# Two-expert routing: expert results scattered to the tokens' places, experts unrolled, combine on plain blocks

### What is the reference?

```python
logits = jax.nn.relu(x @ rw1 + rb1) @ rw2 + rb2
vals, ids = jax.lax.top_k(logits, K)
probs = jax.nn.softmax(vals, axis=-1)
...
pos = jnp.cumsum(m, axis=0) - 1
keep = (pos_tok < CAP).astype(x.dtype)
pos_c = jnp.clip(pos_tok, 0, CAP - 1)
disp = jnp.zeros((E, CAP, Cx), x.dtype).at[ids_f, pos_c].add(xr * keep[:, None])
h = jax.nn.relu(jnp.einsum('enc,ech->enh', disp, ew1) + eb1[:, None, :])
eo = jnp.einsum('enh,ehc->enc', h, ew2) + eb2[:, None, :]
y = eo[ids_f, pos_c] * (probs_f * keep)[:, None]
return y.reshape(Bx, Tx, K, Cx).sum(axis=2)
```

### What does the change do?

- A new table `who` in DRAM holds, for each row of `disp`, the place of its token in a new array `slot` (the place is choice times 4096, plus the token's number). It is first filled with a number out of bounds; then the routing scatters the places as it scatters the token rows, 64 more indirect DMAs of 4 bytes per row.
- `slot` (8 MB) is filled with zeros in the grouped attention, 1 MB with each batch.
- The weights of expert 0 are loaded at the start of layer 1's attention.
- The eight experts are unrolled in one block. Each result tile is scattered from SBUF into `slot` by `who`, right after it is made; `eo` in DRAM and its gather are gone. An expert's rows are laid out over the partitions with 8 rows together.
- The combination is in the same block. It reads `slot` in plain blocks, two of 512 KB for each batch, after all scatters have landed.

```diff
@@ grouped attention
+                sp.wait_ge(blank, 1)
+                sp.dma_start(d["who"].rearrange("(p r) a -> p (r a)", p=P), nobody[:, :]).then_inc(blanked, 16)
...
+                    sp.dma_start(d["slot"].rearrange("(b p r) c -> b p r c", b=B, p=P)[b], zeros[:, None, :].to_broadcast([P, 2 * T // P, C]))\
+                        .then_inc(blanked, 16)
                     store(b, 0)
...
@@ layer1_attention
+                for o, i in first.loads:
+                    sp.dma_start(o, i).then_inc(first.loaded, 16)
...
+                        for j in range(NT):
+                            t = NT * b + j
+                            pool.indirect_dma_start(d["who"][:, :], bass.IndirectOffsetOnAxis(put[:, c, t:t + 1], 0), val[:, c, t:t + 1], None,
+                                                    bounds_check=NE * CAP - 1, oob_is_err=False).then_inc(told, 16)
...
+                pool.wait_ge(told, 32 * NTILE)
...
@@ expert_layers
-        with nc.Fori(0, NE // TURN) as group:
-            with nc.Block() as block:
...
+        blocks = [(e, r) for e in range(NE) for r in range(2)]
...
+                def load(e):
+                    m = e % 2
+                    if e >= 2:
+                        sp.wait_ge(eo_ready, ROWS_E * (e - 1))
+                        sp.wait_ge(to_ready, e - 1)
+                    sp.dma_start(xd[:, m], d["disp"].rearrange("(e p t) c -> e p t c", e=NE, p=P)[e]).then_inc(x_in[m], 16)
+                    sp.dma_start(who[:, m], d["who"].rearrange("(e p t) a -> e p (t a)", e=NE, p=P)[e]).then_inc(x_in[m], 16)
+                    if e:
+                        sp.dma_start(W1[m][:, :, :], d["ew1"][e].rearrange("(c p) n -> p c n", p=P)).then_inc(w_in[m], 16)
...
+                sp.dma_start(ident[:, :], d["ident"]).then_inc(id_in, 16)
+                load(0)
+                load(1)
+                for b in range(B):
+                    sp.dma_start(h[:, NT * b:NT * b + NT, :], d["h3"][b].rearrange("(t p) c -> p t c", p=P)).then_inc(h_in, 16)
+                for e in range(2, NE):
+                    load(e)
+                for m in range(2):
+                    sp.wait_ge(sent[m], 16 * ROWS_E * (NE // 2))
+                for b in range(B):
+                    for c in range(2):
+                        sp.dma_start(y[:, c, NT * b:NT * b + NT, :], d["slot"].rearrange("(c b t p) n -> c b p t n", c=2, b=B, p=P)[c, b])\
+                            .then_inc(y_in[b], 16)
...
             @block.gpsimd
             def _(pool):
-                for t in range(NTILE):
-                    for c in range(2):
-                        pool.indirect_dma_start(y[:, c, t, :], None, d["eo"][:, :],
-                                                bass.IndirectOffsetOnAxis(get[:, c, t:t + 1], 0)).then_inc(got[t // NT], 16)
+                for e in range(NE):
+                    pool.wait_ge(to_ready, e + 1)
+                    for t in range(ROWS_E):
+                        pool.wait_ge(eo_ready, ROWS_E * e + t + 1)
+                        pool.indirect_dma_start(d["slot"][:, :], bass.IndirectOffsetOnAxis(to[:, e % 2, t:t + 1], 0), eo[:, e % 2, t, :], None,
+                                                bounds_check=2 * B * T - 1, oob_is_err=False).then_inc(sent[e % 2], 16)
...
                 for b in range(B):
-                    dve.wait_ge(got[b], 32 * NT)
+                    dve.wait_ge(y_in[b], 32)
```

More of the change, by code:

```diff
@@ L1502, in grouped_attention @@
         og = s.sb("og4", [P, NW, C])
+        zeros = s.sb("zeros4", [P, C])
+        nobody = s.sb("nobody4", [P, NE * CAP // P])
+        blank, blanked = s.sem("blank_ready4"), s.sem("slots_blanked4")
         psS = s.ps("psS4", [P, 2, 512])
@@ L1831, in _ @@
                 sp.wait_ge(stored, 16 * NT * B)
+                sp.wait_ge(blanked, 16 * (B + 1))
             @block.vector
@@ L1835, in _ @@
                 order = Chain(dve, dve_order)
+                nc.vector.memset(zeros[:, :], 0.0)
+                nc.vector.memset(nobody[:, :], float(2 * B * T)).then_inc(blank, 1)
                 def counts(b):
@@ L2038, in merge_streams, with layer1_attention @@
             del due[k]
-def layer1_attention(nc, d, put, get, dlt, keep):
+def layer1_attention(nc, d, put, val, dlt, keep, first):
     HG = 4
@@ L2078, in layer1_attention @@
         rank = s.sb("rank5", [P, NE])
+        iota = s.sb("iota5", [P, NTILE])
+        place = s.sb("place5", [P, 1])
+        told = s.sem("told_5")
         msum = s.sb("msum5", [P, NE])
@@ L2115, in layer1_attention @@
         turned, turned_ready, made, made_ready = [s.sem(n + "_5") for n in ("turned", "turned_ready", "made", "made_ready")]
-        REST_ALL = 16 * 11
+        REST_ALL = 16 * 12
         names = ("h_in", "mv_ready", "sd_ready", "xn_ready", "xt_psum", "xt_ready", "u_psum", "u_ready", "diag_psum", "mask_done",
@@ L2167, in _ @@
                              (rw2[:, :, 0:NE], d["rw2"].rearrange("(c p) n -> p c n", p=P)), (rb2[:, :], d["rb2"].partition_broadcast(P)),
-                             (tri[:, :], d["tri"]), (rank[:, :], d["rank"])):
+                             (tri[:, :], d["tri"]), (rank[:, :], d["rank"]), (iota[:, :], d["iota"][:, 0:NTILE])):
                     sp.dma_start(o, i).then_inc(rest_in, 16)
+                for o, i in first.loads:
+                    sp.dma_start(o, i).then_inc(first.loaded, 16)
                 sp.wait_ge(w_in, 16 * 7)
@@ L2288, in batch @@
                     dve.wait_ge(rest_in, REST_ALL)
+                    if turn == 0 and k == 0:
+                        order.step(nc.vector.tensor_reduce(place[:, :], tri[:, :], AX.X, ALU.add))
+                        order.step(nc.vector.tensor_scalar(iota[:, :], iota[:, :], float(P), None, ALU.mult))
+                        order.step(nc.vector.tensor_scalar(iota[:, :], iota[:, :], place[:, 0:1], float(P - 1), ALU.subtract, ALU.add))
+                        nc.vector.tensor_copy(val[:, 0, :], iota[:, :])
+                        nc.vector.tensor_scalar(val[:, 1, :], iota[:, :], float(B * T), None, ALU.add)
                     dve.wait_ge(w.diag_psum, past.diag_psum + 1)
@@ L2368, in batch @@
                         order.step(nc.vector.tensor_tensor(row[:, :], row[:, :], fl[:, :], ALU.add))
-                        order.step(nc.vector.tensor_copy(get[:, c, own], row[:, :]))
                         order.step(nc.vector.tensor_scalar(fl[:, :], keep[:, c, own], -float(2 * NE * CAP), float(2 * NE * CAP), ALU.mult, ALU.add))
@@ L2585, in _, with __init__ @@
                 merge_streams(batch, when)
+class First:
+    def __init__(self, nc, d, s):
+        self.w1 = s.sb("w1_first", [P, 2, HID])
+        self.w2 = s.sb("w2_first", [P, HC, C])
+        self.b1 = s.sb("b1_first", [P, HC])
+        self.b2 = s.sb("b2_first", [P, C])
+        self.loaded = nc.alloc_semaphore("first_loaded")
+        self.loads = [(self.w1[:, :, :], d["ew1"][0].rearrange("(c p) n -> p c n", p=P)), (self.b1[:, :], d["eb1"][0]),
+                      (self.w2[:, :, :], d["ew2"][0].rearrange("(c p) n -> p c n", p=P)), (self.b2[:, :], d["eb2"][0:1].to_broadcast([P, C]))]
 def experts(nc, d):
@@ L2591, in experts, with expert_layers @@
         put = so.sb("put", [P, 2, NTILE], I32)
-        get = so.sb("get", [P, 2, NTILE], I32)
+        val = so.sb("val", [P, 2, NTILE])
         dlt = so.sb("dlt", [P, NTILE])
         keep = so.sb("keep", [P, 2, NTILE])
[L2595 to L2603, removed]
+        first = First(nc, d, so)
+        layer1_attention(nc, d, put, val, dlt, keep, first)
+        expert_layers(nc, d, dlt, keep, first)
+def expert_layers(nc, d, dlt, keep, first):
     with Scope(nc) as s:
@@ L2606, in expert_layers @@
         xd = s.sb("xd7", [P, 2, ROWS_E, C])
[L2607 to L2610, removed]
+        W1 = [first.w1, s.sb("w1_7", [P, 2, HID])]
+        W2 = [first.w2, s.sb("w2_7", [P, HC, C])]
+        B1 = [first.b1, s.sb("b1_7", [P, HC])]
+        B2 = [first.b2, s.sb("b2_7", [P, C])]
         xT = s.sb("xT7", [P, 2, 2, 512])
@@ L2613, in expert_layers @@
         eo = s.sb("eo7", [P, 2, ROWS_E, C])
+        who = s.sb("who7", [P, 2, ROWS_E])
+        to = s.sb("to7", [P, 2, ROWS_E], I32)
+        h = s.sb("h8", [P, NTILE, C])
+        y = s.sb("y8", [P, 2, NTILE, C])
+        ex = s.sb("ex8", [P, NTILE])
+        sum_ = s.sb("sum8", [P, NTILE])
+        prob = s.sb("prob8", [P, 2, NTILE])
         psA = s.ps("psA7", [P, 4, 512])
@@ L2616, in expert_layers, with weights @@
         psO = s.ps("psO7", [P, 2, 512])
-        w_in = s.sem("w_in7")
-        names = ("in0", "in1", "xt_psum", "xt_ready", "hid_psum", "hid_ready", "eo_psum", "eo_ready", "stored0", "stored1")
+        names = ("id_in", "xt_psum", "xt_ready", "hid_psum", "hid_ready", "eo_psum", "eo_ready", "to_ready", "h_in", "ex_ready",
+                 "summed", "stored", "dve_order")
         S = {n: s.sem(n + "_7") for n in names}
```

(128 more changed lines are left out.)

### What does the profiler show before the change?

How to read it: one execution, slowest core, us unless ns; L and a number is a source line. 1 busy time by engine, 2 the same in 40 slices (tenths; PEclk the granted TensorE clock), 3 DMA queues, 4 the chain that set the end, 5 groups by cost and what they waited for, 6 DMA issues and landing times. The chain is left out here.

```text
span 3720.0 us, 59005 instructions
## 1 busy us (share of the span) xinstructions
PE 3266.2 (88%) x22219; PEld 2131.1 (57%) x22219; DVE 1749.5 (47%) x5007; ACT 1635.7 (44%) x3844; POOL 417.8 (11%) x448
## 2 busy tenths in 40 slices
PE   2888898969999999989999999996999985997990
PEld 1756566646666666655666666654555542665660
DVE  3766657556666668734554455542434340000002
ACT  1646354437667665535554554542342421221210
POOL 4120202021111212100000000000001010000006
PEclk9999998989999999999999999998999997998995
DMA  6010110032212122140000000002000002112206
GB/s 237 23 33 23 33 32 25 20 107 49 56 50 52 46 51 53 44 119 28 27 28 14 27 28 28 18 17 61 29 29 18 18 12 72 47 58 83 93 23 180
DMA packets 151096, 185.09 MB, mean 50 GB/s; under 512 B 27345, under 2 KB 123644, under 8 KB 149792
## 3 DMA queue, kind: packets, MB, share of 16 engines
q1 hardware_dynamic: 143136, 166.55, 14.8%
q0 software_dynamic: 7680, 14.75, 1.4%
HBM read 92.34 MB, written 54.69 MB: 40 GB/s over the span
## 5 line engine op out<-in xcount | busy, mean ns | idle before, releaser
L1289 ACT ACTIVATE E<-sm,nm 128x256 f32<-128x256 f32 (+1 forms) x512 | 240.3, 473 | 247.8 <-DVE nm L1227 247.5
L2716 DVE TENSOR_TENSOR eo<-psO,b 128x256 f32<-128x256 f32 x64 | 27.2, 425 | 491.9 <-PE psO L2686 491.9
L1374 PE MATMUL psR<-zT,wqk 128*128 128x512 f32 x512 | 248.8, 610 | 1.8 <-ACTq L1270 1.8
L2705 ACT ACTIVATE hT<-psA,b 128x512 f32<-128x512 f32 x128 | 88.0, 687 | 332.8 <-PE psA L2675 332.8
L2675 PE MATMUL psA<-xT,w 128*128 128x512 f32 x512 | 226.9, 602 | 1.4 <-ACT xT L2697 1.4
L2252 POOL DMA_INDIRECT disp_dram<-x,put x64 | 63.5, 992 | 1461.8 <-DVE put L2372 1391.8
L2686 PE MATMUL psO<-w,hT 128*128 128x256 f32 x1024 | 225.3, 381 | 1.6 <-ACT hT L2705 1.6
L2686 PEld LDWEIGHTS psO<-w,hT 128*128 128x128 f32 x1024 | 193.2, 190 | 30.8 <-ACT hT L2705 3.2
L606 ACT ACTIVATE E<-psA 128x1024 f32<-128x1024 f32 x176 | 179.1, 1026 | 72.1 <-PE psA L727 34.4
L1227 DVE CUSTOM_DVE_ANT_0 sm<-psS,mask 128x256 f32<-128x256 f32 (+1 forms) x512 | 169.6, 387 | 64.9 <-PE psS L1391 42.9
L1584 PE MATMUL psR<-uT,wkv 128*128 128x384 f32 x512 | 188.1, 496 | 2.4 <-ACT wkv L1744 2.4
(11 more groups left out here) (389 smaller groups left out, 6776.2 us busy)
## 6 DMA issues: line engine op xcount, KB each, us to landing
qk<-rot SPq DMA_DIRECT2D x512, 64.0 KB, 2.0
w<-ew_dram SPq DMA_DIRECT2D x16, 1024.0 KB, 8.9
h<-h_dram SPq DMA_DIRECT2D x24, 512.0 KB, 4.4
disp_dram<-blank SPq DMA_DIRECT2D x4, 2048.0 KB, 15.4
x<-x_dram SPq DMA_DIRECT2D x16, 512.0 KB, 4.4
xd<-disp_dram SPq DMA_DIRECT2D x8, 1024.0 KB, 5.4
eo_dram<-eo SPq DMA_DIRECT2D x8, 1024.0 KB, 6.6
h_dram<-h_emb SPq DMA_DIRECT2D x8, 512.0 KB, 5.8
```

The costliest lines, as they stand in the source:

```text
L1289: last = nc.scalar.activation(E[:, k, q, 2 * P - w:], sm[:, k, q, 2 * P - w:], ACT.Exp, bias=nm[:, k, q:q + 1], scale=-1.0, accum_out=rs[: ...
L1374: last = nc.tensor.matmul(ps, w, zT[:, b % 2, c, :], start=(c == 0), stop=(c == 1))
```

### How fast was the old version?

| what | value |
|---|---|
| median of 3 runs | 3727.25 us (3727.02 to 3728.79) |
| profiled execution, its own time | 3721.77 us |
| profiled execution, span | 3720.0 us |
| TensorE busy | 3266.2 us, 88% |
| VectorE busy | 1749.5 us, 47% |
| ScalarE busy | 1635.7 us, 44% |
| GpSimd busy | 417.8 us, 11% |
| granted TensorE clock, mean | 0.95 |

### What did the forecast say?

TensorE was taken as the limit while the experts run, with time to gain at the loop's turn and behind the last expert. Terms: -53 - 22 + 1.5 + 2.5 + 1 = -70 us, giving 3657 us, range 3642 to 3675.

### What happened to the run time?

Change in run time: -2.2%.

The median fell from 3727.14 us (3726.22 to 3728.79, 4 runs) to 3643.16 us (3642.47 to 3643.83, 4 runs): ratio 0.9778, 95% interval 0.9766 to 0.979, 84 us. The forecast was 3657 us with a range of 3642 to 3675 us.

What follows compares the result with a forecast made beforehand.

Steps and rivals of the forecast that it cites:

- The end: Behind the last expert: 45 us against 98 us filled by 64 gathers issued one by one, 53 us saved.
- The rate: DMA in the final block reads and stores: 363 GB/s, the average in a slice of the loop's turn.
- the last scatter with its landing: Behind the last expert row: only the last scatter to the tokens' places stays, about 5 us with its landing.
- the transfers with first latency and close: At the end: 8.4 MB read and 4.2 MB stored, 35 us, plus 5 us for first latency and close.
- the prediction's sum by transfers: At the end: time summed from 8.4 MB of plain block reads and 4.2 MB of stores, 35 us.
- The loop's turn: Between experts 3 and 4: TensorE's 19.2 us idle and slow first work go when unrolled, about 22 us saved.
- The entry: Before the experts: eight table scatters add 10 us, a shorter wait saves 8 to 9, net cost about 1.5 us.
- Early weights: Loading expert 0's weights early delays the attention's start by an estimated 2 to 3 us.
- Costs elsewhere: Outside the experts: early weights 2.5 us and blanking 1 us in the prediction's sum.
- The blanking: Blanking 8.4 MB in an earlier stage, where the DMA engines are mostly idle, costs about 1 us.
- what was feared on the slow side: Slow table scatters, or blanking delaying eight batches 10 us each and half-rate reads (+35 us): near 3775 us; slower 0.03.

### Why was the prediction right about where the time lies, and 14 us too high?

The forecast was 70 us less, the medians differ by 84 us. The measured 3643.16 us lie 1.2 us above the lower end of the range of 3642 to 3675 us. Every term missed to the same side, so that the time fell inside the range is in part luck.

The main cause of the gain: the 64 indirect DMAs of the results no longer stand behind the last expert. GpSimd needs about 1.28 us for each, whichever way the rows go. Before, it issued 64 gathers when TensorE had nothing left to do, and the end took 97.9 us; now it issues the scatters while TensorE works, and one of them is left, so the end takes 41.5 us. Two runs show it. With half of the gathers left out of an unrolled kernel, its end fell from 98.4 to 62.2 us. With the changed kernel's last 16 scatters held until the last row was made, it rose by 19.3 us, which is 15 times 1.285 us, although the rows were still read in plain blocks. The rest of the gain, 24 us, comes from unrolling: with that alone the kernel took 3702.8 us against 3724.5 us, and the stretch from the first transposes to the last row 463.6 us against 487.3 us.

**The end, forecast 45 us for 98 (53 us saved); measured 41.5 us (56.4 saved).** The mechanism was right. One reading was too coarse: the 98 us of the old end were said to be filled by the 64 gathers, but 6.8 us passed ahead of the first one (the last store, its landing, a barrier), 80.6 us from the first issue to the last, and 10.6 us behind it. The rate was right on the whole: the prediction took 363 GB/s, the average of a 15.5 us slice of another stage, and the trace after shows 381 and 375 GB/s in the first two full slices of the block reads, then 345 to 352 GB/s, and 380 to 390 GB/s while the output is stored. Which slices are reads and which stores is worked out from the bytes, 8.4 MB and then 4.2 MB. The change also moved the load of `h` (4.2 MB) from the end into the experts' time; at these rates that would be 11 to 12 us of transfers, an estimate, and no run puts it back. The oversized terms are the small ones: the last scatter with its landing was set at 5 us and took 3.5 us, and the transfers with first latency and close were set at 40 us and took 38.1 us from the first read's issue to the end. The Trainium skill, in "DMA: Bandwidth & Descriptors", section "Bandwidth", gives a core about 358 GB/s when both cores that share the memory's bandwidth stream, and 425 GB/s as measured for 16 MB with one core alone. Here one core runs: the stores, at up to 390 GB/s, and the loads at the old loop's turn, at up to 444 GB/s in half a microsecond, lie above the first figure and do not disagree with the second; why the block reads stayed at 345 to 352 GB/s no run shows.

**What paces the new end: transfers, not VectorE.** The chain of waits after the change shows VectorE's products back to back, 26 us of them. With 24 of the 64 products left out the span was 3640.9 us against 3640.7 us, so they cost nothing. They fill the time in which 12.6 MB pass; the prediction's sum by transfers was the right one, and the chain alone would have misled.

**The loop's turn, forecast 22 us; measured 23.7 us.** From the start of expert 3's last output matmuls to the end of expert 4's first matmul block it took 51.8 us before and 27.7 us after, 24.1 us less. Of these, 19.2 us are idle time and 2.2 us the slower matmul block (15.89 us up to its successor instead of 13.73 us). The other 2.8 us are the transposes and the copy behind them, 2.6 us, and 0.2 us by which consecutive warm blocks overlap. The forecast had counted 1 us for the transposes, as if their warm time remained, and nothing for the copy; after the change they cost nothing, as they stand where TensorE had waited 0.78 us for ScalarE at the end of the turn. Expert 0's first block, in turn, took 19.2 us with its transposes instead of 18.8 us, which leaves 23.7 us. The granted clock was 0.88 in the 100 us with the turn and 1.00 in the 100 us on either side. Behind the idle time it was 0.50, the level of 1.2 GHz, for the transposes and the first 3.4 us of matmuls, and then rose to 1.00, 2.4 GHz; after the change the matmul block of expert 4 takes its warm 13.90 us.

**The entry, forecast +1.5 us; measured -1.0 us.** This is a step with the wrong sign. The forecast set 10 us for eight table scatters against 8 to 9 us for a shorter wait. The table cost 10.3 us as read from the trace, eight issues of 1.285 us: without its last eight scatters the kernel took 3631.4 us, 11.7 us less, and 11.2 us of that in the entry. The last batch's second row scatter also came 1.9 us later than its place. But from the end of GpSimd's last issue to the first transposes only 10.1 us were left of 23.2 us, 13.1 us saved: 7.0 us between the load of expert 0's rows and the transposes, 2.5 us of a barrier with a wait for the identity matrix, and 3.6 us between the last scatter and the stage's first load. The forecast had not counted the last of these. How much of the 7.0 us comes from no longer waiting for the weights and how much from reading an expert's rows in pieces of 8 KB is not separated by a run; the rows' median time to landing fell only from 5.4 to 4.8 us. Early weights saved a further 4.1 us for the first matmuls, behind this stretch, shown by loading them late. What shortened the 3.6 us stays open: it was 7.8 us in the three profiled kernels that gather (the one before, the one only unrolled, the one with half of the gathers) and 4.2 us after the change, and 3.5 us when token rows came last, so the landing of rows isn't it.

**Costs elsewhere, forecast 3.5 us; measured under 0.5 us between the two traces.** Early weights were to delay layer 1's attention by 2 to 3 us. TensorE's wait there was 9.31 us after and 9.44 us before: they queue while TensorE prepares its matrices. The blanking was to cost 1 us; the grouped attention took 861.4 us with it and 861.3 us without. This is the term that was wrong in kind: transfers were priced by their length, in stretches where nothing waited for them. Nor did anything come of what was feared on the slow side: the table scatters cost 1.28 us each like the others, the blanking lengthened its stage by no more than 0.2 us, and the block reads kept their rate.

The sum: 2.5 us of the 14 us come from the entry, 3 us from the costs elsewhere, 3.4 us from the end and 1.7 us from the turn, 10.7 us together. The other 3 us lie in no stretch that the change touches: between two executions, unchanged stages differ by more than that, and the profiled execution of before was 5.4 us quicker than its median. So the gain is known to some 3 us only: it is 81 or 84 us, by which set of executions of the kernel before is taken.

### What carries over to other kernels?

Indirect DMAs are paid by the piece on the engine that issues them, here 1.28 us for 128 rows, of 4 bytes or of 1 KB. If a result must be rearranged, look for the side of the exchange on which that engine has time: scatter as rows are made, behind a busy TensorE, rather than gather when all is done. Send the index along with the data to make that possible, and count the index's own DMAs where they stand in front of a stage. Before shortening an engine that the chain of waits names, look at whether the DMA engines are full in the same stretch.

### What was not expected of the hardware?

- An indirect DMA of 128 rows costs GpSimd 0.98 us plus 0.30 us with rows of 4 bytes and with rows of 1 KB alike. The Trainium skill, in "DMA: Bandwidth & Descriptors", section "Anatomy of one DMA", says that the fixed part of a DMA from setup to completion, about 2.0 us, doesn't scale with the bytes. This trace agrees as far as it goes: the issuing takes the same with either size, and the scatters of 1 KB rows landed in 2.1 us at the median.
- In one stretch with full DMA engines, loads from DRAM ran at 345 to 352 GB/s for most of it, and stores to DRAM at 380 to 390 GB/s. That is no rule for loads and stores: at the loop's turn of the kernel before, loads ran at 358 to 444 GB/s in most slices of half a microsecond. What sets the rate is open.
- Stages without any change took up to 7 us longer or shorter from one execution to the next: the first transposes of the experts came at 3134.8 us in one kernel and at 3141.6 us in another that is the same up to there. Stretches of one trace, not whole times, made differences of 1 us readable.
